# Attention stage of a fused DCNv3, attention and MoE layer: norm and gate steps of VectorE laid anew between the units

## What was changed

The steps of the second norm and of the gate get other units: `C_STEPS` and `EARLY_GATES` name them by (group, unit). The norm's scaling (`second`) and the shifted logits, which stood ahead of a unit's `collect`, come behind it. `gate_second` is cut into two functions, which are called in different units for block 0. On POOL the root (`rstd`) comes ahead of `add_slots` of the same unit. `EARLY_GATES` also sets where TensorE and ScalarE do the transposes, the gate product and the gate's exponential of a block: for block 0 they come one group sooner. No operation is added or removed, and none changes its size.

```diff
@@ -1247,10 +1247,10 @@
         GATES = 8
         GWS = 4
         T_AT, L_AT, O_AT, W_AT = 7, 0, 4, 5
-        C_STEPS = {(3, 3): ("sum", 0), (4, 2): ("centred", 0), (4, 3): ("square", 0), (5, 2): ("variance", 0), (5, 3): ("second", 0),
-                   (6, 2): ("sum", 1), (6, 3): ("centred", 1), (7, 2): ("square", 1), (7, 3): ("variance", 1), (8, 2): ("second", 1),
-                   (8, 3): ("sum", 2), (9, 2): ("centred", 2), (9, 3): ("square", 2), (10, 2): ("variance", 2), (10, 3): ("second", 2)}
-        EARLY_GATES = {6: 0, 9: 1}
+        C_STEPS = {(3, 1): ("sum", 0), (3, 2): ("centred", 0), (3, 3): ("square", 0), (4, 2): ("variance", 0), (4, 3): ("second", 0),
+                   (5, 1): ("sum", 1), (5, 2): ("centred", 1), (6, 2): ("square", 1), (6, 3): ("variance", 1), (7, 3): ("second", 1),
+                   (7, 2): ("sum", 2), (8, 2): ("centred", 2), (8, 3): ("square", 2), (9, 1): ("variance", 2), (10, 1): ("second", 2)}
+        EARLY_GATES = {5: 0, 9: 1}
         GATE_ROWS_AT = 10
         AHEAD = len(EARLY_GATES)
         assert NU % GU == 1
@@ -1944,11 +1944,20 @@
 
             def gate_second(c):
 
+                gate_sum(c)
+                gate_weights(c)
+
+            def gate_sum(c):
+
                 s, n, p = c * GWS, columns(c), c % 2
                 dve.wait_ge(s_ge, c + 1)
                 V.tensor_reduce(g_sum[:, 0, 0:n], ge[:, p, 0:n], AX.X, ALU.add).then_inc(s_w, 1)
                 dve.wait_ge(s_w, s + 1)
                 V.reciprocal(g_sum[:, 1, 0:n], g_sum[:, 0, 0:n]).then_inc(s_w, 1)
+
+            def gate_weights(c):
+
+                s, n, p = c * GWS, columns(c), c % 2
                 dve.wait_ge(s_w, s + 2)
                 V.tensor_tensor(g_p[:, 0:n], ge[:, p, 0:n], g_sum[:, 1, 0:n].unsqueeze(2).to_broadcast([TP, n, E]), ALU.mult).then_inc(s_w, 1)
                 dve.wait_ge(s_w, s + 3)
@@ -1988,10 +1997,8 @@
                     centre("c", b)
                 elif step == "square":
                     square("c", b)
-                elif step == "variance":
+                else:
                     mean_square("c", b)
-                else:
-                    norm_second("c", b)
 
             for t in range(1, NTB + 5):
                 if t - 1 < NTB:
@@ -2020,8 +2027,6 @@
                     attend(q - 2)
                 if n == NU - 2:
                     attend(NG - 3)
-                if k == 0 and q - 1 in EARLY_GATES:
-                    shifted_logits(EARLY_GATES[q - 1])
                 if k == 1 and q + 1 < NG:
                     split_keys(q + 1)
                     first_bound(q + 1)
@@ -2029,26 +2034,43 @@
                     bounds(q + 1)
                 if k == 3 and q + 2 < NG:
                     extremes(q + 2)
-                if (q, k) in C_STEPS:
-                    norm_step(*C_STEPS[q, k])
-                if k == 1 and q - 1 in EARLY_GATES:
-                    greater(EARLY_GATES[q - 1])
-                if k == 0 and q - 2 in EARLY_GATES and n < NU - 1:
-                    equal(EARLY_GATES[q - 2])
-                if k == 1 and q - 2 in EARLY_GATES:
-                    equal_before(EARLY_GATES[q - 2])
-                if k == 2 and q - 2 in EARLY_GATES:
-                    ahead_of(EARLY_GATES[q - 2])
-                if k == 3 and q - 2 in EARLY_GATES:
-                    rank(EARLY_GATES[q - 2])
-                if (q, k) == (9, 0):
+                step, b = C_STEPS.get((q, k), ("", 0))
+                if step not in ("", "second"):
+                    norm_step(step, b)
+                if (q, k) == (6, 1):
+                    greater(0)
+                if (q, k) == (6, 2):
+                    equal(0)
+                if (q, k) == (7, 1):
+                    equal_before(0)
+                if (q, k) == (7, 2):
+                    ahead_of(0)
+                if (q, k) == (8, 1):
+                    rank(0)
+                if (q, k) == (8, 2):
                     chosen(0)
-                if (q, k) == (9, 1):
-                    gate_second(0)
+                if (q, k) == (8, 3):
+                    gate_sum(0)
+                if (q, k) == (9, 2):
+                    gate_weights(0)
+                if (q, k) == (10, 2):
+                    greater(1)
+                if (q, k) == (10, 3):
+                    equal(1)
+                if (q, k) == (11, 1):
+                    equal_before(1)
+                if (q, k) == (11, 2):
+                    ahead_of(1)
+                if (q, k) == (11, 3):
+                    rank(1)
                 if n:
                     collect(n - 1)
+                if step == "second":
+                    norm_second("c", b)
+                if k == 3 and q in EARLY_GATES:
+                    shifted_logits(EARLY_GATES[q])
+            collect(NU - 1)
             chosen(1)
-            collect(NU - 1)
             for c in range(NTB + 1):
                 for e in range(E):
                     if e == 0 and AHEAD <= c + 1 < NTB:
@@ -2133,11 +2155,11 @@
                 q, k = divmod(n, GU)
                 if GU <= n + 2 < NU:
                     diagonal(n + 2)
-                if n:
-                    add_slots(n - 1)
                 if C_STEPS.get((q, k), ("",))[0] == "variance":
                     b = C_STEPS[q, k][1]
                     rstd(norm_number("c", b), columns(b))
+                if n:
+                    add_slots(n - 1)
             add_slots(NU - 1)
             for b in range(3, NTB):
                 rstd(norm_number("c", b), columns(b))
```

## What the kernel has to compute

```python
x = conv_block(x)                                  # norm, DCNv3, norm, MLP: not touched
t = x.reshape(B, 56 * 56, 64)
n = ln(t)
Q, K, V = n @ Wq.T + bq, n @ Wk.T + bk, n @ Wv.T + bv
scores = einsum('bti,btj->btij', Q, K) * scale     # a 64x64 matrix for each token
t = t + einsum('btij,btj->bti', softmax(scores, -1), V)
n = ln(t)                                          # the norm ("c") whose steps are moved
probs = softmax(n @ gate_w + gate_b)               # 8 experts: the gate steps that are moved
vals, idx = top_k(probs, 2)
out = t + sum_e weight_e(vals, idx) * (gelu(n @ W1[e] + b1[e]) @ W2[e] + b2[e])
```

## The kernel as it stood

| what | value |
|---|---|
| time, median of 3 runs | 1231.26 us (1228.88 to 1233.99) |
| the profiled execution's own time | 1231.54 us |
| its span, slowest of 8 cores | 1229.5 us (the others 1218.8 to 1225.8) |
| PE / DVE / ACT / POOL busy | 1149.3 / 1110.5 / 1019.9 / 686.9 us |
| first to last sums of a unit (`a_ps`) | 991.6 to 1144.9 us |

### Its profile

The page is one execution under the profiler, slowest core; times in us unless marked ns, Lnnn a source line. Parts: engine busy times, 40 slices in busy tenths (PEclk is TensorE's granted clock), DMA queues, the critical chain, the costliest instruction groups (busy, mean ns, idle before and its releaser), DMA issues. The chain is left out here.

```text
span 1229.5 us, 26027 instructions; the slowest of 8 cores (1218.8 to 1229.5 us)
## 1 busy us (share of the span) xinstructions
PE 1149.3 (93%) x9169; PEld 970.2 (79%) x9169; DVE 1110.5 (90%) x4109; ACT 1019.9 (83%) x1058; POOL 686.9 (56%) x861
## 2 busy tenths in 40 slices
PE   5989999998999999999999999999997899998898
PEld 3889988998999999999999999999996633332444
DVE  7689999999999999999999999999996648898875
ACT  3789999898999989999998989899973467676666
POOL 2687776776677755545555555555545236665210
PEclk9989999999999999999999999999997679999999
DMA  1999999999999999998998779889941000002264
GB/s 36 212 255 250 243 246 248 245 240 233 232 250 249 246 235 241 236 243 238 240 246 237 208 218 246 221 234 256 252 111 40 1 1 1 1 2 70 71 189 131
DMA packets 69626, 226.02 MB, mean 184 GB/s; under 512 B 24441, under 2 KB 28467, under 8 KB 69427
## 3 DMA queue, kind: packets, MB, share of 16 engines
q1 hardware_dynamic: 69496, 224.36, 72.0%
HBM read 219.43 MB, written 3.53 MB: 181 GB/s over the span
## 5 line engine op out<-in xcount | busy, mean ns | idle before, releaser
L578 PE MATMUL t_ps<-tab,hx 112*124 112x116 f32 (+1 forms) x7200 | 826.4, 276 | 30.5 <-DVE acc L944 20.5
L578 PEld LDWEIGHTS t_ps<-tab,hx 112*124 112x124 f32 (+1 forms) x7200 | 808.3, 191 | 56.6 <-DVE acc L944 34.6
L944 DVE CUSTOM_DVE_ANT_0 t_ps<-t_ps,hy 124x261 f32<-124x261 f32 (+1 forms) x1600 | 630.2, 460 | 18.9 <-PE t_ps L578 17.9
L702 ACT ACTIVATE ab<-ab,hat_bias 112x1488 f32<-112x1488 f32 (+1 forms) x336 | 453.1, 1403 | 7.5 <-DMA ab<-px_dram 7.4
L987 POOL TENSOR_TENSOR dy<-iota_y,py 128x522 f32<-128x522 f32 x224 | 222.4, 994 | 343.2 <-DVE hx L890 315.2
L944 DVE DVE_READ_ACCUMULATOR2_ANT acc<- 124x1 f32 (+1 forms) x1600 | 219.6, 137 | 0.0
L1011 POOL TENSOR_TENSOR hy<-dy,mask 128x522 f32<-128x522 f32 x224 | 213.7, 975 | 5.4 <-ACT dy L696 3.0
L890 DVE TENSOR_SCALAR hx<-ab 112x1488 f32<-112x1488 f32 (+1 forms) x224 | 204.4, 913 | 10.3 <-ACT ab L702 5.4
L710 ACT ACTIVATE hx<-ab 112x1488 f32<-112x1488 f32 (+1 forms) x112 | 146.6, 1309 | 0.1
L692 ACT ACTIVATE dy<-dy 128x1044 f32<-128x1044 f32 (+1 forms) x112 | 109.2, 975 | 38.2 <-POOL dy L987 38.1
L1586 ACT ACTIVATE e<-s_ps 128x1024 f32<-128x1024 f32 x98 | 95.5, 1022 | 29.0 <-PE s_ps L1319 27.4
(11 more groups left out here) (166 smaller groups left out, 876.1 us busy)
## 6 DMA issues: line engine op xcount, KB each, us to landing
ab<-px_dram SPq DMA_DIRECT2D x192, 651.0 KB, 8.4
ab<-px_dram SPq DMA_DIRECT2D x144, 504.0 KB, 7.3
gates<-g_dram SPq DMA_DIRECT2D x24, 512.0 KB, 6.8
px_dram<-px_raw SPq DMA_DIRECT2D x4, 279.0 KB
x_in<-in_x_dram SPq DMA_DIRECT2D x6, 128.0 KB, 8.9
s_in<-samp_dram SPq DMA_DIRECT2D x6, 128.0 KB, 9.0
out_dram<-o_sb SPq DMA_DIRECT2D x6, 128.0 KB, 6.2
x<-tap_sum SPq DMA_DIRECT2D x12, 56.0 KB, 6.1
```

The lines of the kernel that those rows point to most:

```text
L578: return nc.tensor.matmul(t_ps[0:m, slot(n, p), 0:YC], hx[:, g % 2, first:first + m], tab[:, g * YC:(g + 1) * YC], start=True, stop=True)
L702: nc.scalar.activation(v, v, ACT.Abs, bias=hat_bias[:, 0:1]).then_inc(s_ab, 1)
L944: i = V.tensor_tensor_reduce(out=tv, in0=tv, in1=hy[0:m, g % 2, l], scale=1.0, scalar=0.0, op0=ALU.mult, op1=ALU.add, accum_out=acc[0:m, g ...
```

## Timing with the edit

Change in run time: -0.4%.

The changed kernel takes 1228.42 us (median of 18 runs; 1224.0 at best) against 1231.47 us of the kernel before (18 runs). The ratio is 0.996, 95% interval 0.994 to 0.9979. The two medians are 3.05 us apart; the ratio stands for some 4.9 us, and its interval, 2.6 to 7.4 us, holds both. The profiled execution took 1226.21 us.

A forecast was written before the change was run, and what follows sets the result against it. TensorE leads inside a group (11.21 of 11.99 us). Gains of 3.1 us less 1.0 and 0.6 make 1.5 us off 1231.26 us, plus little for POOL's order: 1229.5 us predicted, between 1226.0 and 1232.8.

The forecast's parts named there:

- the norm and gate work between the units: Six groups take 78.89 us against 71.94 without such steps: 6.95 us in all, about 2 of it TensorE work that stays.
- The sum behind it: Expected net gain from the moved norm and gate steps: 3.1 - 1.0 - 0.6 = 1.5 us.
- POOL's order: POOL's root ahead of its slot sums in the same unit: adds little to the 1.5 us gain.
- Two pairs of variance and root in neighbouring units: Norm steps on VectorE and POOL: the change can win about 1.3 us for each of the two.
- Scaling behind the product: The norm's scaling placed behind the product in unit 3, twice: costs 0.5 us each.
- plain group: Four units taken as carrying no norm or gate step: 11.99 us, TensorE working 11.21 and VectorE 10.14.
- The logits ahead of attend: Three steps moved ahead of attend: up to 0.6 us per block, against some 0.3 behind it.
- The spread of the gate steps: Gate steps laid over different units: gives perhaps 0.5 us more.
- The way to a slower kernel: Scalings and logits stretch to 1.26 us beside POOL, delay attend in four groups, TensorE falls behind: about 1234 us.

## Looking back

### Why the prediction held the time, and which of its steps failed

The prediction was 1229.5 us, 1.8 us below before, and no change by over 0.5%. Measured were 1228.42 us and a ratio of 0.996. The direction and the size class were right: the norm and gate work between the units cost only 6.95 us in six groups, so that a new layout of it could not win much. The figure itself held in part by luck. The sum behind it was 1.5 us off the attention stage (here: from the first unit's product to the last). On cores of like start the stage became shorter by 5.2 us (149.9 to 144.7), over three times as much, 0.42% of the whole and close to the bound of 0.5%; and the causes were weighed wrongly.

**The main cause: POOL's root of the variance no longer holds up VectorE and TensorE in two groups, and TensorE's clock no longer falls behind the second of them.** In group 5 of the kernel before, POOL finished `qd`, the diagonal operand of a later unit, at 1058.5 us, stood idle for 1.16 us until VectorE had taken a unit's product, did the slot sums, and only then the root, from 1060.50 to 1061.52 us, although the variance was ready at 1058.6 us. The root put off two things: the scaling on VectorE, and the next `qd`, for which TensorE then waited. Two parts of the change mend this, and either does most of it alone. With nothing but the root put ahead of the slot sums in the kernel before, the root runs in POOL's idle time; the two groups with variance and scaling in neighbouring units fell from 13.63 to 12.00 and from 14.07 to 12.24 us, the stage took 144.45 us, and the ratio was 0.9958 (0.9934 to 0.9983), as with the whole change. With the new places and the slot sums ahead of the root as before, the stage took 145.6 us (one run). The prediction added "little" for POOL's order. Beside the new places it gives 0.9 us; without them it gives all of it.

**Two pairs of variance and root in neighbouring units, about 1.3 us each.** The stop was seen rightly, and put too low: with the order exchanged, the two groups lost 1.63 and 1.83 us. In the first of them VectorE's wait of 0.96 us for the root came with a scaling of 1.26 us, which takes 0.42 us elsewhere. But the wait alone was not the cost either. Drawing the pairs apart by one unit, with POOL's order as before, gained 0.57 us in one group and 0.14 us in the other (ratio 0.9983, 0.997 to 0.9997). The scaling waited no longer, the `qd` behind the root did. The step that failed is the reading of a wait as the cost of the pair, without following what else stood behind the awaited instruction on its own engine. The new places drew the pairs apart too, and without POOL's order they gave 2.2 us in groups 4 to 10. With both, it is 3.1, which is 0.4 us less than the order alone (3.5): in sum the new places bring nothing once the root stands first.

**The clock was not in the sum at all.** In the kernel before TensorE paused twice around the start of group 11: 0.72 us for `qd`, and, after 2.1 us of work, 1.39 us for the update of u (0.7 to 0.8 us where the clock was low by then). On seven of eight cores the granted clock fell to 0.50, the 1.2 GHz level. On three it fell right behind the second pause, for 3.4 us. On the other four it fell already between the two, some 1.3 us after the end of the first, for 6.8 us, so there the second pause cannot be what let it fall. The stretch from the attend of group 11 to the last unit's product took 16.4 to 16.9 us on these seven, and 15.0 us on the eighth. So 1.5 to 1.9 us of the gain is the clock's. In the changed kernel and in the five kernels of the experiments it stayed up there on every core. It hung on little: with the variance of the last block one unit sooner the group was only 0.14 us shorter, with pauses of 0.78 and 1.38 us that lay 4.2 us of work apart, and the clock stayed up on all eight cores. The eighth core of the kernel before paused for 0.70 and 1.40 us at the same places without a fall, and pauses of 0.51 and 1.39 us at the end of group 5 were followed by a fall on no core. That the same program let the clock fall at two different places, or not at all, agrees with the Trainium skill, page "TensorE: Matmul & The Clock Gate", section "What's actually happening", which says that the clock follows how busy the array has lately been, and that the monitor runs free of the kernel's own start. What exactly tips it is not shown by these runs.

**Scaling behind the product, twice, 0.5 us each.** This was put too high. Group 4, with a variance and such a scaling, took 12.33 us, group 7 the same: 0.33 us above a plain group, all steps included. From the last product of the group to the first of the next it is 3.27 us with the scaling between them and 3.16 us in a plain group, so that 0.11 us of its 0.42 us is left: the update of u behind it falls less into POOL's next `qd` and takes 0.63 instead of 0.85 us. The scaling's own length goes by what POOL is doing. It took 1.26 us where it began 0.06 us after a `qd` of POOL, and outlasted that. Where the two began within 0.01 us of each other it took 0.42 us, and `qd` took 1.32 us instead of 1.04. Behind the product POOL was idle when it began, and it took 0.42 us. The Trainium skill, page "GPSIMD Engine Reference", section "Specifications", says that POOL's path to SBUF is shared with VectorE, with contention where VectorE reads two SBUF inputs; the scaling reads two, and the durations of this case agree with it.

**The logits ahead of attend, 0.3 us worse per block.** The sign was wrong. With the logits put back behind attend the changed kernel's stage was 145.15 us instead of 144.7 (one run). Ahead of attend they put it off by 0.6 us, but nearly all of that comes back: the update of u then falls at the end of POOL's `qd` and takes 0.29 us instead of 0.86. From the last product of the group to the first of the next it is 3.16 us, as in a plain group. With the logits behind attend it is 3.70 us, and TensorE waits for the first of them (1.22 us). The prediction counted whatever stands behind the last product in full; it did not ask what the delay would move out of POOL's way.

**The spread of the gate steps, 0.5 us.** It was not tried apart, and what it gave stays open. Group 8 fell from 12.64 to 12.00 us, a plain group's time, and group 6 from 12.99 to 12.22, but the transposes and gate product of block 0 moved from group 6 to group 5 with it, and groups 4 and 5 carry what was laid there.

**A plain group takes 11.99 us.** This base held, though the group it was read from is not empty: group 4 carries the centring and squaring of block 0, and VectorE is busy for 10.14 us in it. Group 2, which carries no norm or gate step, has VectorE busy for 9.35 us and takes 11.99 us too. That is the clearest sign that a small step in a wait costs nothing.

The way to a slower kernel (all moved steps stretched to 1.26 us beside POOL) did not come about: behind the product the scaling ran at 0.42 us, and the logits' three steps took 0.18 to 0.23 us each.

### What to carry to other kernels

When an engine waits for a helper's result, read the helper's own timeline around it: is it idle ahead of an instruction in whose shadow the awaited one could run, and what stands behind the awaited one? Here one exchange of two neighbouring pieces of POOL's program gave as much as a new layout of all norm and gate steps on VectorE together with it, and drawing producer and consumer apart by one unit, with the old order, gave half (2.7 of 5.5 us off the stage, most of that by the clock). Before counting a stop by its length alone, look at the granted clock behind it: here the fall cost 1.5 to 1.9 us beside a stop of about 1.8. And before counting a delay in full, see what it moves out of another engine's way: the logits' 0.6 us cost nothing where they took the update of u out of POOL's `qd`.

### What the runs showed of the hardware

- Two pauses of TensorE, 0.72 and 1.39 us with 2.1 us of work between them, came with a fall to 1.2 GHz on seven of eight cores: on three behind the second pause, for 3.4 us, on four before it, for 6.8 us (the work between was slower there and the second pause 0.7 to 0.8 us). It cost 1.5 to 1.9 us. Nearly the same pauses on the eighth core let the clock stand.
- The same scaling of 128x256 float32 took 0.42 us when POOL was idle at its start and 1.26 us where it began 0.06 us into POOL's 1.04 us product. Where both began within 0.01 us, the scaling took 0.42 us and POOL's product 1.32 us.
- The update of u (128x128 float32) took 0.85 to 0.86 us where it began some 0.3 us into POOL's `qd`, and 0.29 us where it began 0.1 us before the end of it.
- Stretches of one kernel repeat within 0.04 us between cores and runs as long as the clock is the same, while whole runs scatter by several us. A change of 0.1 us can be read from the groups where no timing would show it.
